# A macaron block on one core: key and query biases as a row of their weights, queries on the key path, and a new step order

## The chip, the cores and the metric

The kernel runs on one core of one Trainium2 chip. The metric is the device time of one execution in microseconds (us). A time quoted for a kernel is the median of several executions; the trace shows one profiled execution.

## The reference

The block is a feed-forward layer with a mixture of experts, a linear attention, and the same feed-forward layer again, each added to the running activations `x` of 4 batches of 512 tokens with 128 features:

```python
x = x + 0.5 * ffn(layernorm(x))
x = x + attention(layernorm(x))
x = x + 0.5 * ffn(layernorm(x))

# ffn: 8 experts, hidden 512, the best 2 of 8 by token
logits = (x @ gate_w + gate_b) / 0.9
probs  = softmax(top2(logits))
out    = sum_e probs[e] * (gelu(x @ w1[e] + b1[e]) @ w2[e] + b2[e])
out    = layernorm(out) * ln_g + ln_b

# attention: 16 heads of 64
q = x @ wq + bq;  k = x @ wk + bk;  v = x @ wv + bv
qm, km = elu(q) + 1, elu(k) + 1
y = (qm @ (km.T @ v)) / (qm . sum(km) + 1e-6)
out = y @ wo + bo
```

## The kernel before

There are five engines with a queue of their own each: TensorE (PE), VectorE (DVE), ScalarE (ACT), GpSimd (POOL) and SyncE (SP, which starts the transfers). Every engine walks the same list of steps, `ORDER`, a text at the top of the file, and issues in that order those steps in which it has a part. Semaphores order the engines against each other. So the place of a step in `ORDER` is its place in up to five queues at once, and a step that waits holds up all that stands behind it on its engine.

**The feed-forward layers.** One of the four batches is dense (batch 0 in the first layer, batch 3 in the second): 16 units, one for each expert and half of the batch. The other three batches are routed. POOL scatters their tokens by expert into the DRAM tensor `sorted` (steps `sc`, L1303, eight indirect transfers a batch), and they come back as 19 blocks of 256 rows (`ldx` by SP at L507, `tin` transposes them on PE at L602). A unit is `up` (PE L626, GELU by ACT at L826) and `down` (PE L645, the bias by DVE). The first layer runs its dense units first, and `tin.0.0` of the first block stands on PE after `down.0.13`. The last 11 blocks load weights by the plan (`ldw1`, `ldw2`). Afterwards POOL gathers the rows (`gat`, L1318).

**The routing of batches 1 to 3.** `stats` (DVE, then the reciprocal deviation `rstd` on POOL, L1252 and L1253), `norm` (DVE L961), `tr` (PE transposes, ACT copies), `lg` (logits on PE, L580), `glog` and `rank.0.1` (a chain of some 28 small DVE instructions for the three batches together), `pos.0.1` (PE L588 and L589, slots on DVE L1040 to L1043), then the scatters. The first scatter also waits until `sorted` is filled with zeros (`filled`), and the rank waits for the constants that the POOL step `marks` writes (`route_ready`). The POOL step `gain` (L1282) waits for `ln_loaded`, the loads of the gain and shift vectors.

**The attention**, batch by batch. `xT` transposes the normed tokens and splits them into a rounded part `xh` and the rest `xl`. `K` (L552 to L554) multiplies them with the split key weights `Ah`, `Al` in three products for each half of 1,024 columns, and a fourth product (L687) adds the key bias: `ones2`, two rows of ones, times `bkr`, the bias plus one split in two rows. So PSUM holds k + 1; ACT takes exp(k + 1 - 1) (L854), and DVE takes max(min(exp, 1), k + 1) (step `Kf`, L1180). `Q` has the three products alone; ACT adds the bias by column and makes exp and relu in four passes (L865, L866), and DVE adds them (`Qf`, L1192). The weights are split by POOL (`wsplit`, L1366 and L1367) out of `stage`, into which SP loads them, 128 rows of 4 KB each. `prep` (POOL) prepares the value fold and waits in its second part for the load of `wo`.

**SP's queue at the start.** The loads stand in the queue in this order: batch 0 of `x`, the small gate weights, expert 1, the expert biases, the other batches and experts, gain and shift, the five zero fills of `sorted` (L481, 7.9 MB), `wq` and `wk` (L483), `wo` (L484), the two rows of the key bias (L486). Only then come the steps of `ORDER`, the first of which is `ldx.0.0`.

Of the kernel before, what the change touches and what calls it, by code (L numbers as in the profile page):

```python
# [62 lines left out]
sc.0.1 down.0.14 regs.0.9 sc.0.2 sc.0.3 st.0.2 tin.0.1.C up.0.16 down.0.15 tin.0.2.C up.0.17 down.0.16 tin.0.3.C  # L63
ostats.0.0.0.2 up.0.18 bkrow down.0.17 tin.0.4.C ldx.0.7 regs.0.10 prep.0 up.0.19 st.0.3 down.0.18 ostats.0.0.2.4
ldx.0.8 tin.0.5.C up.0.20 down.0.19 tin.0.6.C up.0.21 down.0.20 tin.0.7.C regs.0.11 st.0.4 ldx.0.9 ldw1.0.8 regs.0.12
up.0.22 xsh.0.0 xsh.0.1 st.0.5 down.0.21 ldw2.0.8 ldx.0.10 ldw1.0.9 regs.0.13 fin.0.0.0.2 tin.0.8.C st.0.6 ldw2.0.9
ldx.0.11 up.0.23 ldw1.0.10 regs.0.14 st.0.7 ldw2.0.10 ldx.0.12 ldw1.0.11 down.0.22 regs.0.15 st.0.8 fin.0.0.2.4
ldw2.0.11 prep.1 prep.2 ldx.0.13 wsplit.0 tin.0.9.C up.0.24 down.0.23 ldw1.0.12 bvwo.A regs.0.16 tin.0.10.C up.0.25
down.0.24 tin.0.11.C st.0.9 ldw2.0.12 ldx.0.14 stats.1.0.0.4 up.0.26 ldw1.0.13 down.0.25 tin.0.12.C regs.0.17 up.0.27
down.0.26 st.0.10 wsplit.1 ldw2.0.13 ldx.0.15 tin.0.13.C up.0.28 ldw1.0.14 down.0.27 tin.0.14.C up.0.29 down.0.28  # L70
regs.0.18 st.0.11 ldw2.0.14 ldx.0.16 ldw1.0.15 st.0.12 ldw2.0.15 ldx.0.17 ldw1.0.16 st.0.13 ldw2.0.16 ldx.0.18
tin.0.15.C up.0.30 down.0.29 tin.0.16.C gat.0.1.0.2 wvT.A up.0.31 down.0.30 VW.0.A norm.1.0.0.4 tin.0.17.C up.0.32
down.0.31 VW.1.A ldw1.0.17 st.0.14 tin.0.18.C up.0.33 down.0.32 up.0.34 ldw2.0.17 ldw1.0.18 xT.0.C down.0.33 down.0.34
st.0.15 K.0.0 K.0.1 K.0.2 ldw2.0.18 Kf.0.0 Kf.0.1 K.0.3 gat.0.1.2.4 Kf.0.2 Kf.0.3 kv.0.0 kv.0.1 st.0.16 Q.0.0 Qf.0.0
st.0.17 st.0.18 comb.0.1 ostats.0.1.0.4 kvout.0 fin.0.1.0.4 kv.0.2 kv.0.3 Q.0.1 Qf.0.1 ksum.0 stats.1.1.0.4 Q.0.2
Qf.0.2 Q.0.3 Qf.0.3 G.0 norm.1.1.0.4 den.0 denz.0 xT.1.A z.0.0 z.0.1 z.0.2 out.0.0 z.0.3 gat.0.2.0.4 gat.0.3.0.4
comb.0.2 ostats.0.2.0.4 K.1.0 out.0.1 out.0.2 K.1.1 K.1.2 kv.1.0 Kf.1.0 xsh.0.2 fin.0.2.0.4 out.0.3 Kf.1.1 outc.0
K.1.3 kv.1.1 stats.1.2.0.4 Kf.1.2 Q.1.0 Kf.1.3 Qf.1.0 Q.1.1 kv.1.2 Q.1.2 norm.1.2.0.4 Qf.1.1 oT.0 stats.2.0.0.4 kv.1.3
Qf.1.2 xT.2.A Q.1.3 ksum.1 K.2.0 K.2.1 Qf.1.3 Kf.2.0 Kf.2.1 den.1 denz.1 kvout.1 K.2.2 Kf.2.2 norm.2.0.0.4 kv.2.0
K.2.3 kv.2.1 Kf.2.3 G.1 comb.0.3 tr.2.0.0.4.A lg.2.0.A glog.2.0 z.1.0 z.1.1 Q.2.0 Q.2.1 rank.2.0 kv.2.2 out.1.0 z.1.2  # L80
z.1.3 ostats.0.3.0.4 Qf.2.0 out.1.1 out.1.2 pos.2.0.A probs.2.0 xsh.0.3 Q.2.2 fin.0.3.0.4 Qf.2.1 stats.1.3.0.4 Qf.2.2
kv.2.3 ksum.2 out.1.3 oT.1 outc.1 sc.2.0 norm.1.3.0.4 kvout.2 Q.2.3 Qf.2.3 xT.3.A G.2 K.3.0 K.3.1 stats.2.1.0.4 Kf.3.0
den.2 Kf.3.1 K.3.2 K.3.3 denz.2 kv.3.0 kv.3.1 norm.2.1.0.4 tr.2.1.0.4.A Kf.3.2 Kf.3.3 lg.2.1.A glog.2.1 z.2.0 z.2.1
kv.3.2 z.2.2 Q.3.0 z.2.3 Qf.3.0 out.2.0 out.2.1 Q.3.1 Q.3.2 outc.2 rank.2.1 Qf.3.1 out.2.2 out.2.3 pos.2.1.A probs.2.1
Q.3.3 oT.2 stats.2.2.0.4 sc.2.1 Qf.3.2 Qf.3.3 kv.3.3 norm.2.2.0.4 kvout.3 denz.3 ksum.3 den.3 tr.2.2.0.4.A lg.2.2.A
glog.2.2 rank.2.2 pos.2.2.A sc.2.2 z.3.0 G.3 ldx.2.0 ldx.2.1 z.3.1 z.3.2 out.3.0 outc.3 z.3.3 ldx.2.2 probs.2.2
plan.2.A out.3.1 out.3.2 out.3.3 ldx.2.3 tin.2.0.C tin.2.1.C ldx.2.4 st.2.0 ldx.2.5 regs.2.8 oT.3 stats.2.3.0.4 up.2.0
st.2.1 ldx.2.6 regs.2.9 tin.2.2.C st.2.2 ldx.2.7 norm.2.3.0.4 up.2.1 down.2.0 tin.2.3.C up.2.2 down.2.1 tin.2.4.C
up.2.3 down.2.2 tr.2.3.0.4.C tin.2.5.C up.2.4 down.2.3 regs.2.10 st.2.3 xsh.2.0 xsh.2.1 lg.2.3.C glog.2.3 ldx.2.8
rank.2.3 regs.2.11 tin.2.6.C st.2.4 up.2.5 down.2.4 ldx.2.9 ldw1.2.8 regs.2.12 tin.2.7.C st.2.5 ldw2.2.8 ldx.2.10  # L90
up.2.6 down.2.5 tin.2.8.C ldw1.2.9 up.2.7 regs.2.13 st.2.6 down.2.6 tin.2.9.C up.2.8 ldw2.2.9 ldx.2.11 ldw1.2.10
down.2.7 regs.2.14 tin.2.10.C st.2.7 ldw2.2.10 ldx.2.12 ldw1.2.11 regs.2.15 st.2.8 up.2.9 ldw2.2.11 ldx.2.13 ldw1.2.12
regs.2.16 st.2.9 ldw2.2.12 ldx.2.14 down.2.8 ldw1.2.13 xsh.2.2 regs.2.17 st.2.10 tin.2.11.C up.2.10 ldw2.2.13 ldx.2.15
down.2.9 tin.2.12.C up.2.11 down.2.10 ldw1.2.14 regs.2.18 tin.2.13.C st.2.11 ldw2.2.14 up.2.12 down.2.11 tin.2.14.C
up.2.13 down.2.12 tin.2.15.C ldx.2.16 up.2.14 down.2.13 tin.2.16.C ldw1.2.15 st.2.12 ldw2.2.15 probs.2.3 ldx.2.17
ldw1.2.16 st.2.13 ldw2.2.16 ldx.2.18 up.2.15 down.2.14 tin.2.17.C up.2.16 down.2.15 ldw1.2.17 tin.2.18.C up.2.17
# [1322 lines left out]
```

## Time and profile before

| what | value |
|---|---|
| median of 3 runs | 514.41 us (513.2 to 519.17) |
| the profiled execution's own time | 515.23 us |
| its span, first to last instruction | 513.5 us |
| mean granted TensorE clock | 0.939 |
| TensorE busy | 457.1 us (89%) |
| VectorE, ScalarE, GpSimd busy | 247.0, 210.9, 209.9 us |
| bytes moved | 46.71 MB |

The page's time is 1.7 us over the span, and the profiled execution lies 0.8 us above the median. The granted clock is 1.0 at 2.4 GHz and 0.5 at 1.2 GHz. An engine's busy time says nothing about which stage it fell in; for that the trace was read stage by stage.

### The profile page before, as it was taken

Reading aid. Unit: us, or ns where it says so; the run is one execution under the profiler, and the core shown is the slowest. Engines: PE = TensorE matmul, PEld = TensorE weight load, DVE = VectorE, ACT = ScalarE, POOL = GpSimd, SP = SyncE. Lnnn points to the kernel's source line nnn. Section 1 sums busy time; section 2 is a strip of 40 time slices with the busy share of each in tenths; the row PEclk is TensorE's granted clock in tenths of the full one; section 3 lists DMA queues with packets and bytes.
Section 4 is the critical chain, followed back from the end, with each engine's and each line's share of the span. In section 5 each row is a group of like instructions: output and inputs, shape, how many; then the busy total and the mean of one; then the engine's idle time right before and its main releaser. Section 6 shows DMA issues by size and latency. Waiting matters only on the chain.

```text
span 513.5 us, 8055 instructions
## 1 busy us (share of the span) xinstructions
PE 457.1 (89%) x2673; PEld 365.6 (71%) x2673; DVE 247.0 (48%) x706; ACT 210.9 (41%) x488; POOL 209.9 (41%) x314
## 2 busy tenths in 40 slices
...
DMA packets 54367, 46.71 MB, mean 91 GB/s; under 512 B 4739, under 2 KB 47796, under 8 KB 53686
## 3 DMA queue, kind: packets, MB, share of 16 engines
...
q10 hardware_dynamic: 754, 0.55, 0.3%
q8 instruction: 22, 0.36, 0.3%
q14 instruction: 19, 0.16, 0.1%
...
## 4 chain that ended last, share of the span: by engine, by line
PE 62%; DVE 9%; POOL 8%; issue 6%; SPq 5%; DMA 5%; ACT 3%; DVEq 0%; POOLq 0%; ACTq 0%
PE psA L626 16%; PE psB L645 16%; PE psC L757 5%; POOL sorted L1303 4%; PE psB L706 4%; PE psA L552 4%; POOL got L1318 3%; PE psA L687 3%; PE psA L553 2%; PE psA L554 2%; PE psC L739 2%; DMA wr<-in_L_ffn_w_dram 2%; PE psA L727 2%; PE psA L748 1%; DVE qm L1192 1%
## 5 line engine op out<-in xcount | busy, mean ns | idle before, releaser
L826 ACT ACTIVATE R<-psA,cols 128x256 f32<-128x256 f32 x192 | 75.1, 475 | 79.2 <-PE psA L626 79.1
L645 PEld LDWEIGHTS psB<-W,R 128*128 128x128 f32 x768 | 94.0, 194 | 5.6 <-ACT R L826 3.0
L645 PE MATMUL psB<-W,R 128*128 128x128 f32 x768 | 94.7, 277 | 2.2 <-ACT R L826 2.2
L1318 POOL DMA_INDIRECT got<-sorted,slots x48 | 46.4, 966 | 107.8 <-DMA sorted<-ysb 92.8
L626 PE MATMUL psA<-xTd,W 128*128 128x256 f32 x256 | 66.2, 406 | 0.0
L626 PEld LDWEIGHTS psA<-xTd,W 128*128 128x128 f32 x256 | 49.9, 205 | 6.5
L1252 POOL TENSOR_SCALAR ve<-mv 128x4 f32<-128x4 f32 (+1 forms) x23 | 9.8, 426 | 100.2 <-DVE mv L924 99.7
L826 ACT ACTIVATE R<-psA,b1o 128x256 f32<-128x256 f32 x88 | 34.5, 475 | 31.3 <-PE psA L626 31.3
L645 PEld LDWEIGHTS psB<-wr,R 128*128 128x128 f32 x352 | 42.5, 192 | 1.0
L626 PE MATMUL psA<-xsT,wr 128*128 128x256 f32 x176 | 41.9, 381 | 1.5 <-DMA wr<-in_L_ffn_w_dram 1.5
L645 PE MATMUL psB<-wr,R 128*128 128x128 f32 x352 | 42.7, 275 | 0.0
L1098 DVE TENSOR_TENSOR ysb<-psB,b2r 128x256 f32<-128x256 f32 x22 | 9.3, 423 | 64.5 <-PE psB L645 64.5
L1107 DVE TENSOR_TENSOR yd<-psB,b2all 128x256 f32<-128x256 f32 x32 | 13.5, 422 | 48.7 <-PE psB L645 48.4
L626 PEld LDWEIGHTS psA<-xsT,wr 128*128 128x128 f32 x176 | 31.7, 190 | 5.5 <-issue 2.1
L865 ACT ACTIVATE X<-psA,cols 128x512 f32<-128x512 f32 x32 | 22.2, 692 | 32.6 <-PE psA L554 29.5
L854 ACT ACTIVATE X<-psA,less 128x1024 f32<-128x1024 f32 x16 | 17.8, 1114 | 39.9 <-PE psA L687 39.9
L1180 DVE SCALAR_TENSOR_TENSOR km<-X,psA 128x1024 f32<-128x1024 f32 x16 | 19.5, 1221 | 25.8 <-ACT X L854 13.4
L757 PE MATMUL psC<-qm,Gs 128*128 128x512 f32 x64 | 31.1, 625 | 0.0
L626 PE MATMUL psA<-xsT,W 128*128 128x256 f32 x128 | 30.4, 380 | 0.0
L706 PE MATMUL psB<-km,xn 128*128 128x512 f32 x64 | 30.2, 602 | 0.0
L1303 POOL DMA_INDIRECT sorted<-xn,slots x24 | 23.5, 978 | 14.0 <-DVE slots L1043 7.0
L1303 POOL DMA_INDIRECT sorted<-tokr,slots x24 | 23.7, 987 | 8.3 <-issue 6.8
...
## 6 DMA issues: line engine op xcount, KB each, us to landing
...
got<-sorted,slots POOLq DMA_INDIRECT x48, 2.5
```

The costliest lines, as they stand in the source:

```text
L552: nc.tensor.matmul(o, ah, bh, start=start, stop=False)
L626: last = nc.tensor.matmul(ps(st)[:, c * ROWS:(c + 1) * ROWS], w[:, c * P:(c + 1) * P], src, start=True, stop=True)
L645: last = nc.tensor.matmul(bank(g)[:, t * P:(t + 1) * P], hid[:, g % 2, c * ROWS + t * P:c * ROWS + (t + 1) * P], w[:, c, :], start=(c == 0 ...
L687: last = nc.tensor.matmul(ps(st)[:, cs], ones2[:, :], bkr[:, cs], start=False, stop=True)
L706: last = nc.tensor.matmul(psB[:, j, :], xn[:, ti, :], km[:, ti % 2, j * BANK:(j + 1) * BANK], start=(i == 0), stop=(i == ST - 1))
L757: last = nc.tensor.matmul(psC[:, 1, :], Gs[:, c, :], qm[:, c, :], start=(c == 0), stop=(c == HP - 1))
L826: last = nc.scalar.activation(hid[:, g % 2, cs], ps(st)[:, cs], ACT.Gelu, bias=bias)
L854: nc.scalar.activation(X[:, fslot(k), :], ps(st), ACT.Exp, bias=less1[:, :]).then_inc(X_ready, 1)
L865: nc.scalar.activation(X[:, fslot(k), cs], ps(st)[:, cs], ACT.Exp, bias=bias)
L1180: nc.vector.scalar_tensor_tensor(km[:, ti % 2, :], X[:, fslot(k), :], 1.0, ps(("K", n, i)), ALU.min, ALU.max)\
L1303: nc.gpsimd.indirect_dma_start(out=xs[:, :], out_offset=bass.IndirectOffsetOnAxis(ap=slots[:, k, ST * c + t:ST * c + t + 1], axis=0), in_= ...
L1318: nc.gpsimd.indirect_dma_start(out=got[:, c % 2, k, t, :], out_offset=None, in_=xs[:, :], in_offset=bass.IndirectOffsetOnAxis(ap=slots[:, ...
```

## The change

1. **Bias rows.** The normed tokens sum to zero over their features, so one feature can be given up: row 0 of the `wq` and `wk` weights is subtracted from the other 127 rows, and the freed row holds the bias. `stage` is loaded in two parts (rows 1 to 127 of the weight, and the bias as row 0), and a third load writes weight row 0 into 127 rows of the buffers `row0` (the tiles `Gs` and `kxT`). POOL subtracts (one more 128x1024 instruction for each weight) and scales row 0 by 1/16 (one more 1x1024 instruction). `xh` and `xl` get 16 in row 0, by ACT's scale and bias and by a maximum on DVE. `ones2`, `bkr`, the step `bkrow` and the fourth product of `K` are gone.
2. **Queries on the key path.** `Q` is one exp pass on ACT, and `Qf` takes max(min(exp, 1), q + 1) with q + 1 from PSUM.
3. **SP's queue.** `gw` and `gb` come after expert 1 and the expert biases; the fills stand between the loads of experts 5 to 7; gain and shift come after the fills; then SP waits for `row0_ready`, which POOL raises within `marks`, and loads the six parts of `wq` and `wk`, and `wo`.
4. **The order.** Units of the dense batch come before the routing of the other batches; `bias.A` is first on PE; `gain` stands ahead of `stats.0.3` and `marks`; `consts`, `prep` and `wsplit` stand behind the scatters; the attention steps are interleaved in another way.

```diff
@@ ORDER (its beginning and the steps behind the scatters) @@
-stats.0.0.0.2 stats.0.0.2.4 norm.0.0.0.2 norm.0.0.2.4 tr.0.0.0.2.C stats.0.1.0.4 norm.0.1.0.4 tr.0.0.2.4.C
-tr.0.1.0.4.C lg.0.0.C marks glog.0.0 rank.0.0 lg.0.1.C stats.0.2.0.4 bias.A stats.0.3.0.4 probs.0.0 norm.0.2.0.4
-up.0.0 up.0.1 down.0.0 glog.0.1 norm.0.3.0.4 consts up.0.2 down.0.1 tr.0.2.0.4.C up.0.3 down.0.2 tr.0.3.0.4.C lg.0.2.C
-glog.0.2 lg.0.3.C glog.0.3 rank.0.1 up.0.4 down.0.3 up.0.5 down.0.4 up.0.6 ldx.0.0 pos.0.1.C probs.0.1 down.0.5 up.0.7
-down.0.6 up.0.8 ldx.0.1 down.0.7 up.0.9 down.0.8 up.0.10 down.0.9 gain up.0.11 down.0.10 up.0.12 plan.0.C down.0.11
-up.0.13 down.0.12 ldx.0.2 ldx.0.3 up.0.14 down.0.13 tin.0.0.C up.0.15 ldx.0.4 st.0.0 ldx.0.5 regs.0.8 st.0.1 ldx.0.6
...
+stats.0.0.0.2 stats.0.0.2.4 bias.A norm.0.0.0.2 norm.0.0.2.4 tr.0.0.0.2.C tr.0.0.2.4.C lg.0.0.C glog.0.0 rank.0.0
+up.0.0 probs.0.0 up.0.1 stats.0.1.0.4 stats.0.2.0.4 gain norm.0.1.0.4 ldx.0.0 down.0.0 up.0.2 down.0.1 up.0.3
+stats.0.3.0.4 norm.0.2.0.4 tr.0.1.0.4.C marks down.0.2 up.0.4 down.0.3 up.0.5 lg.0.1.C glog.0.1 norm.0.3.0.4
+tr.0.2.0.4.C down.0.4 lg.0.2.C glog.0.2 ldx.0.1 tr.0.3.0.4.C lg.0.3.C glog.0.3 up.0.6 rank.0.1 pos.0.1.C probs.0.1
+sc.0.1 sc.0.2 sc.0.3 xsh.0.0 ldx.0.2 down.0.5 up.0.7 plan.0.C down.0.6 up.0.8 down.0.7 up.0.9 consts down.0.8 up.0.10
+down.0.9 up.0.11 down.0.10 ldx.0.3 up.0.12 down.0.11 up.0.13 down.0.12 prep.0 up.0.14 down.0.13 tin.0.0.C up.0.15
+down.0.14 ldx.0.4 st.0.0 ldx.0.5 regs.0.8 tin.0.1.C up.0.16 st.0.1 prep.1 ldx.0.6 down.0.15 regs.0.9 st.0.2 ldx.0.7
+regs.0.10 st.0.3 wsplit.0 ldx.0.8 regs.0.11 st.0.4 wsplit.1 tin.0.2.C up.0.17 down.0.16 tin.0.3.C up.0.18 down.0.17
...
@@ SP @@
             load_expert(4)
-            load_expert(5)
-            sp.dma_start(x[:, 3 * ST:, :], x_v[:, 3 * ST:, :]).then_inc(x_loaded[3], 16)
-            load_expert(6)
-            load_expert(7)
-            sp.dma_start(gain[:, :], ln_g.partition_broadcast(P)).then_inc(ln_loaded, 16)
-            sp.dma_start(shift[:, :], ln_b.partition_broadcast(P)).then_inc(ln_loaded, 16)
             sp.wait_ge(zeros_ready, 1)
...
-            for a, b in ((0, 24), (24, 48), (48, 72), (72, 96), (96, per)):
-            for u in range(2):
-                sp.dma_start(stage[:, u, :], att_w[u]).then_inc(aw_loaded[u], 16)
+            fill(0, 24)
+            load_expert(5)
+            fill(24, 48)
+            load_expert(6)
+            fill(48, 72)
+            load_expert(7)
+            fill(72, 96)
+            fill(96, per)
+            sp.dma_start(gain[:, :], ln_g.partition_broadcast(P)).then_inc(ln_loaded, 16)
+            sp.dma_start(shift[:, :], ln_b.partition_broadcast(P)).then_inc(ln_loaded, 16)
+            sp.wait_ge(row0_ready, 1)
+            for u, b in enumerate((bq, bk)):
+                sp.dma_start(stage[1:P, u, :], att_w[u][1:P, :]).then_inc(aw_loaded[u], 16)
+                sp.dma_start(stage[0:1, u, :], b.rearrange("h m -> (h m)").rearrange("(a n) -> a n", a=1)).then_inc(aw_loaded[u], 16)
+                sp.dma_start(row0[u][1:P, :], att_w[u][0, :].partition_broadcast(P - 1)).then_inc(aw_loaded[u], 16)
             sp.dma_start(wo_sb[:, :, :], wo.rearrange("(c j) m d -> (j m) c d", j=2)).then_inc(wo_loaded, 16)
-            for u in range(2):
-                sp.dma_start(bk2[u:u + 1, :], bk.rearrange("h m -> (h m)").rearrange("(a n) -> a n", a=1)).then_inc(bk_loaded, 16)
@@ PE, step K @@
-                        split3(ps(st)[:, cs], xh[:, n % 2, ts_], xl[:, n % 2, ts_], Ah[:, 1, cs], Al[:, 1, cs], True, False)
-                        last = nc.tensor.matmul(ps(st)[:, cs], ones2[:, :], bkr[:, cs], start=False, stop=True)
+                        last = split3(ps(st)[:, cs], xh[:, n % 2, ts_], xl[:, n % 2, ts_], Ah[:, 1, cs], Al[:, 1, cs], True, True)
@@ ACT, steps xT and Q @@
-                    nc.scalar.copy(xh[:, n % 2, :], ps(st)[:, 0:TOK]).then_inc(axh_ready, 1)
-                elif kind == "K":
+                    if n == 0:
+                        act.wait_ge(aw_ready, 2)
+                    nc.scalar.activation(xh[:, n % 2, :], ps(st)[:, 0:TOK], ACT.Identity, bias=row_add[:, :], scale=row_keep[:, :])\
+                        .then_inc(axh_ready, 1)
+                elif kind in ("K", "Q"):
...
-                    for q in range(2):
-                        cs = slice(q * BANK, (q + 1) * BANK)
-                        bias = cols[:, 32 + 2 * j + q:33 + 2 * j + q]
-                        nc.scalar.activation(X[:, fslot(k), cs], ps(st)[:, cs], ACT.Exp, bias=bias)
-                        last = nc.scalar.activation(R[:, fslot(k), cs], ps(st)[:, cs], ACT.Relu, bias=bias)
@@ DVE, step Qf @@
-                    nc.vector.scalar_tensor_tensor(dst, X[:, fslot(k), :], 1.0, R[:, fslot(k), :], ALU.min, ALU.add)\
+                    nc.vector.scalar_tensor_tensor(dst, X[:, fslot(k), :], 1.0, ps(("Q", n, i)), ALU.min, ALU.max)\
                         .then_inc(feature_ready, 1)
@@ POOL, steps marks and wsplit @@
+                    nc.gpsimd.memset(row_keep[:, :], 1.0)
+                    nc.gpsimd.memset(row_add[:, :], 0.0)
+                    link(nc.gpsimd.memset(row_max[:, :], FAR))
+                    nc.gpsimd.memset(row_keep[0:1, :], 0.0)
+                    nc.gpsimd.memset(row_add[0:1, :], ROW0)
+                    nc.gpsimd.memset(row_max[0:1, :], ROW0)
+                    for u in range(2):
+                        nc.gpsimd.memset(row0[u][0:1, :], -1.0)
                     link(nc.gpsimd.engine_nop())
+                    pool.engine_nop().then_inc(row0_ready, 1)
...
-                    pool.wait_ge(aw_loaded[u], 16)
+                    pool.wait_ge(aw_loaded[u], 48)
+                    link(nc.gpsimd.tensor_tensor(stage[:, u, :], stage[:, u, :], row0[u], ALU.subtract))
+                    link(nc.gpsimd.tensor_scalar(stage[0:1, u, :], stage[0:1, u, :], 1.0 / ROW0, 1.0, ALU.mult, ALU.mult))
```

## Rows read from the trace of the kernel before

**Rows 1.** The windows view by stage: busy time and count of each engine, clock, transfers

```profile
19.00:84.60 65.60, 58.89 (x375) 54.41 (x374) 33.15 (x130) 24.88 (x63) 40.58 (x55) 0.92 0.47 182
84.60:170.60 86.00, 85.19 (x579) 79.83 (x579) 19.13 (x56) 43.92 (x105) 19.03 (x18) 0.97 0.47 135
170.60:369.30 198.70, 172.69 (x789) 100.50 (x788) 136.18 (x312) 72.96 (x144) 105.96 (x90) 0.92 0.06 20
```

**Rows 2.** The timeline of TensorE: a K step, a wait, a Q step

```profile
170.57 0.48 PE L552 MATMUL psA<-Ah,xh 128*128 128x512 f32 x1
...
173.18 0.50 PE L552 MATMUL psA<-Ah,xh 128*128 128x512 f32 x1
...
203.42 3.64 PE L739 MATMUL psC<-qm,ksum 128*32 128x256 f32 x32 [4.75 <-DVE qm L1192]
...
326.75 0.39 PE L552 MATMUL psA<-xh,Ah 128*128 128x512 f32 x1
...
328.11 3.59 PE L757 MATMUL psC<-qm,Gs 128*128 128x512 f32 x8
```

**Rows 3.** Groups by line and shape: busy, mean ns of one, idle before, releaser

```profile
L1192 DVE SCALAR_TENSOR_TENSOR qm<-X,R 128x1024 f32<-128x1024 f32 x16 | 21.0, 1319 | 8.7 <-ACT R L866 8.7
L1180 DVE SCALAR_TENSOR_TENSOR km<-X,psA 128x1024 f32<-128x1024 f32 x16 | 19.5, 1221 | 25.8 <-ACT X L854 13.4 <-PE psB L706 10.4 <-POOL kt L1382 1.4
L854 ACT ACTIVATE X<-psA,less 128x1024 f32<-128x1024 f32 x16 | 17.8, 1114 | 39.9 <-PE psA L687 39.9
L866 ACT ACTIVATE R<-psA,cols 128x512 f32<-128x512 f32 x32 | 22.2, 694 | 0.0
```

**Rows 4.** The timeline of TensorE: the slots' product and the first block

```profile
47.89 0.36 PE L588 MATMUL psC<-got,below 128*128 128x96 f32 x2
...
84.63 0.66 PE L602 MATMUL psC<-ident,xsb 128*128 128x128 f32 x2 [6.02 <-DMA xsb<-sorted]
```

**Rows 5.** The timeline of GpSimd: marks' first and last, a memset, gain, scatters, first split

```profile
13.05 0.21 POOL L1262 MEMSET below<- 128x128 f32 x1
...
16.77 0.19 POOL L1277 TENSOR_SCALAR_AFFINE_SELECT first_row<-first_row 128x8 f32<-128x8 f32 x1
...
22.92 1.01 POOL L1253 TENSOR_TENSOR rstd<-ve,half 128x4 f32<-128x4 f32 x1
23.88 0.95 POOL L1325 MEMSET kt<- 128x1024 f32 x1
...
42.73 0.32 POOL L1282 TENSOR_SCALAR gain<-gain 128x128 f32<-128x128 f32 x1
...
50.48 1.24 POOL L1303 DMA_INDIRECT sorted<-xn,slots  x1 [7.03 <-DVE slots L1043]
...
115.68 2.36 POOL L1367 TENSOR_TENSOR Al<-X,Ah 128x1024 fp32r<-128x1024 f32 x1
```

**Rows 6.** The timeline of VectorE: a norm, the rank's first and last

```profile
28.28 1.69 DVE L961 TENSOR_SCALAR xn<-x,mv,rstd 128x128 f32<-128x128 f32 x4
...
37.56 0.19 DVE L972 TENSOR_TENSOR got<-psC,gb 128x32 f32<-128x32 f32 x1 [1.56 <-PE psC L580]
...
43.12 0.17 DVE L1016 COPY carry<-got 128x8 f32<-128x8 f32 x1
```

**Rows 7.** Transfers by line: KB of each, median us from issue to landing

```profile
X<-in_L_attn_wq_dram SPq DMA_DIRECT2D x1, 512.0 KB, 20.0
km<-in_L_attn_bk_dram SPq DMA_DIRECT2D x2, 4.0 KB
rows<-in_L_attn_bv_dram ACTq DMA_DIRECT2D x1, 4.0 KB
```

**Rows 8.** The timeline of SP's queue: when the load of wq is issued

```profile
22.06 1.14 SPq L483 DMA_DIRECT2D X<-in_L_attn_wq_dram  x1
```

**Rows 9.** The windows view in 2 us: the last two numbers are transfer share and GB/s

```profile
32.00:34.00 2.00, 2.00 (x17) 1.92 (x16) 0.00 (x0) 1.14 (x4) 1.64 (x4) 1.00 1.01 430
```

**Rows 10.** The chain in order of time: the first block's load (start, us)

```profile
82.36 2.13 DMA xsb<-sorted
```

More of the change, by code:

```diff
@@ L35 @@
 FAR = -3.0e38
+ROW0 = 16.0
 WARM_UP = 12
@@ L62 @@
-up.0.13 down.0.12 ldx.0.2 ldx.0.3 up.0.14 down.0.13 tin.0.0.C up.0.15 ldx.0.4 st.0.0 ldx.0.5 regs.0.8 st.0.1 ldx.0.6
[L63 to L96, printed above, removed]
@@ new lines @@
+down.0.27 tin.0.14.C up.0.29 st.0.11 ldw2.0.14 ldx.0.16 ldw1.0.15 st.0.12 ldw2.0.15 ldx.0.17 ldw1.0.16 down.0.28
+st.0.13 ldw2.0.16 tin.0.15.C ldx.0.18 up.0.30 down.0.29 ldw1.0.17 tin.0.16.C norm.1.0.0.4 up.0.31 down.0.30 tin.0.17.C
+up.0.32 down.0.31 st.0.14 tin.0.18.C up.0.33 down.0.32 up.0.34 down.0.33 xT.0.C down.0.34 gat.0.1.0.2 K.0.0 K.0.1
+K.0.2 Kf.0.0 K.0.3 kv.0.0 Kf.0.1 gat.0.1.2.4 Kf.0.2 kv.0.1 Q.0.0 Q.0.1 kv.0.2 Kf.0.3 Qf.0.0 Qf.0.1 comb.0.1
+ostats.0.1.0.4 kv.0.3 Q.0.2 ksum.0 ldw2.0.17 Qf.0.2 Q.0.3 fin.0.1.0.4 Qf.0.3 ldw1.0.18 stats.1.1.0.4 st.0.15 denz.0
@@ new lines @@
+rank.2.0 Q.2.0 Qf.2.0 out.1.0 z.1.2 out.1.1 kv.2.2 pos.2.0.A probs.2.0 kv.2.3 fin.0.3.0.4 Q.2.1 out.1.2 Qf.2.1 Q.2.2
+stats.1.3.0.4 Qf.2.2 kvout.2 ksum.2 z.1.3 Q.2.3 norm.1.3.0.4 Qf.2.3 outc.1 out.1.3 oT.1 stats.2.1.0.4 xT.3.A G.2 K.3.0
+norm.2.1.0.4 Kf.3.0 K.3.1 Kf.3.1 den.2 denz.2 K.3.2 K.3.3 Kf.3.2 Kf.3.3 ldx.2.0 kv.3.0 kv.3.1 z.2.0 z.2.1 z.2.2
+out.2.0 ldx.2.1 ldx.2.2 tr.2.1.0.4.A z.2.3 lg.2.1.A Q.3.0 Q.3.1 glog.2.1 rank.2.1 outc.2 Qf.3.0 ldx.2.3 ldx.2.4 Qf.3.1
+out.2.1 out.2.2 sc.2.0 out.2.3 pos.2.1.A st.2.0 oT.2 stats.2.2.0.4 Q.3.2 Q.3.3 probs.2.1 Qf.3.2 ksum.3 Qf.3.3 sc.2.1
@@ new lines @@
+kv.3.2 den.3 norm.2.2.0.4 tr.2.2.0.4.A ldx.2.5 denz.3 kv.3.3 lg.2.2.A glog.2.2 rank.2.2 G.3 regs.2.8 st.2.1 kvout.3
+pos.2.2.A probs.2.2 ldx.2.6 regs.2.9 sc.2.2 z.3.0 z.3.1 out.3.0 out.3.1 z.3.2 z.3.3 outc.3 plan.2.A st.2.2 out.3.2
+out.3.3 tin.2.0.C oT.3 stats.2.3.0.4 norm.2.3.0.4 xsh.2.0 tin.2.1.C up.2.0 ldx.2.7 regs.2.10 tin.2.2.C up.2.1 st.2.3
+down.2.0 tin.2.3.C up.2.2 down.2.1 tin.2.4.C xsh.2.1 tr.2.3.0.4.C up.2.3 down.2.2 tin.2.5.C up.2.4 down.2.3 lg.2.3.C
+glog.2.3 rank.2.3 tin.2.6.C ldx.2.8 xsh.2.2 probs.2.3 up.2.5 down.2.4 tin.2.7.C up.2.6 down.2.5 tin.2.8.C regs.2.11
```

98 lines of the change are left out of this document (48 added, 50 removed).

## The prediction

> **What bounds the kernel now.** I cut the span first at its three turning points with the windows view: dense units up to 84.6 us, routed blocks up to 170.6, attention up to 369.3 [rows 1]. In the blocks TensorE is busy 85.2 of 86.0 us, in the attention 172.7 of 198.7, in the dense stage 58.9 of 65.6. So TensorE bounds the kernel, and a gain is worth its face value only where TensorE gets fewer instructions or waits less. Then I read the timeline of TensorE for those waits. The one that decides this case stands at the first block: its transposes stand idle for 6.0 us until the load `xsb` lands [rows 4]. The reader should follow that wait back: `xsb` is issued when the scatters have landed and takes 2.1 us [rows 10]; GpSimd's first scatter starts at 50.5, after the slots [rows 5]; these follow the product at 47.9 [rows 4]. Anything that holds up this load moves all that follows: dense work that comes sooner cannot fill the gap, because TensorE's queue has `tin.0.0` in it after `down.0.13`, as before.
>
> **The bias product of K.** A K step runs from 170.57 to 173.18, 2.61 us; a Q step, the same six products, from 326.75 to 328.11, 1.36 us [rows 2]. The two bias products thus cost 1.25 us a step, and 16 steps [rows 3] make 20.0 us. They lie on TensorE in a stage where it is busy 87% of the time.
>
> **Queries on the key path.** A Q step now keeps ScalarE busy for four passes of 0.69 us, about 2.8; the key form is one pass of 1.11 us, and `Qf` goes from 1.32 to the 1.22 us of `Kf` [rows 3]. This lies beside TensorE except where TensorE waits for the last `Qf`, which it does once for 4.75 us [rows 2]. PSUM now comes free after `Qf` (1.11 + 1.22 = 2.33 us) instead of after ScalarE (2.8), which is no loss while VectorE is on time; it is busy 136 of 199 us [rows 1]. I take 3 us for it and for the new order of the attention. Together the attention gives back 23 us. The bounds: 28, if the 4.75 us wait goes and others with it; 12, if the shorter K leaves TensorE waiting for VectorE and the gathers, whose lengths do not change. The new form of `xT` costs what it did to within a tenth of a us, four times, and is left out.
>
> **More work on GpSimd.** Each `wsplit` gets one more 128x1024 instruction of 2.4 us [rows 5] and one of about 1 us. With `consts` and `prep` it now stands behind the scatters. Its cover is the time until the fold in the late blocks, some 40 us after the first one; I cost it at nothing. Without that cover TensorE would wait at the fold for `prep.2`, for at most these 7 us.
>
> **The scatters start later.** The step `gain` now stands on GpSimd ahead of the `rstd` of batch 3 and of `marks`, and it waits for gain and shift, which SP now issues behind the fills. SP's transfers land in their order: `wq`, issued at 22.06 behind the fills, takes 20.0 us and lands at 42.06 [rows 7, 8]. Gain and shift take the place just ahead of it. At 430 GB/s [rows 9] its own 524 KB are 1.2 us, so they land at 40.8. From there, by durations of before: gain and shift 0.8 (41.6), `rstd` of batch 3 with its `ve` 1.3 (42.9), `norm` 1.7 (44.6) [rows 5, 6], transpose, copy and logits 2.7 (47.3, an estimate by the pace of the same steps), `glog.0.3` and the rank from 37.56 to 43.29, 5.7 (53.0) [rows 6], then from the product to the first scatter 50.48 - 47.89 = 2.6 (55.6) [rows 4, 5]. That is 5.1 us later than now. All the extra dense work ahead of it on TensorE hides none of it, since the chain runs over GpSimd and VectorE. The bounds are -4, if gain lands early (the scatters wait for the fills in any case), and +8.
>
> **The six loads.** This is the term that decides. `marks` begins at 42.9 and takes 3.9 us up to the `first_row` select; the two 1x1024 memsets add about 0.95 each and six small ones 0.6 [rows 5], so `row0_ready` comes at 49.3 and the first load starts at about 50. Four of the six loads have 127 rows of 4 KB, 520 KB each. Every large load of the kernel has 128 rows today, which sixteen engines can share evenly; 430 GB/s [rows 9] is 26.9 GB/s for each. 127 is a prime. If a transfer is only ever cut into equal shares of rows, all of it goes to one engine, and takes 520 / 26.9 = 19.3 us; four take 77.4. If it is spread over sixteen, four take 4.8. No row of before shows such a shape. The nearest are the loads of 1 and 8 rows: the listing has no landing time for them, while it has one for `wq` with its 128 rows [rows 7], so at least their completion is counted in another way. That, with the arithmetic, makes me take one engine. The Trainium skill, "DMA: Bandwidth & Descriptors", section "Why a DMA increments its semaphore by 16 and not by 1", says that a transfer runs on the largest number of engines up to 16 that divides the slowest dimension of both sides, and names 127 partitions as a case that gets one. By this rule the sum is the one below, by a spread over sixteen it is the first rival's; no row here shows which.
>
> What waits behind them: `ldx.0.0` stands in SP's queue behind these loads, and a part of it must come through the same engine. The 24 scatters put 24 x 64 KB / 16 = 98 KB on that engine in the same time, 3.7 us; `wo` adds its share, 1.2 us. So the engine is free at 50.0 + 77.4 + 3.7 + 1.2 = 132.3, and `xsb` lands 2.1 us later, at 134.4, instead of 84.6 now: 49.8 us later. The scatters' own delay (88 instead of 82) vanishes in it. TensorE stands still for all of it, since its dense units are done by about 86. GpSimd waits in `prep.1` for `wo` and needs some 17 us more for the splits, done at about 151; the first that needs them, the fold, stands ten blocks of 3.7 us behind `tin.0.0`. The bounds of the loads: an engine by itself may be somewhat faster or slower than one of sixteen at full load, 18 to 22 us a load, which makes 44 to 60 us.
>
> **The sum.** 513.5 (span) + 49.8 - 23 = 540.3. The profiled execution's time is 1.7 us over its span, so 542.0; the median of the runs lies 0.8 below the profiled one, so 541 us, 5% slower. From the first block to the end of the blocks and in the second feed-forward layer I change nothing.
>
> **Rivals.**
> - *The loads are shared by sixteen engines* (faster): the four then land by 55, long before the scatters do. The first block is late by the 5.1 us of `gain` alone: 514.4 + 5.1 - 23 = 496.5. For it speaks that all loads in the trace with a landing time are quick; against it, the missing landing times of the odd shapes. The point from which it decides: `ldx.0.0` can be issued at 82.4 + 5.1 = 87.5 at the soonest, so loads of less than (87.5 - 50) / 4 = 9.4 us each cost nothing. Chance 0.14.
> - *One engine, and the attention gives back little* (slower still): K's products go, and TensorE waits for VectorE and for the gathers of batches 1 to 3 instead. 12 instead of 23 makes 552; with loads of 22 us, 562. For it: VectorE is busy 136 of 199 us, and its in-order queue has the gathered batch ahead of the last `Qf`. Against it: the 16 K steps of the trace run back to back. Chance 0.17.
> - *One engine, but `gain` doesn't hold up `marks`*: the loads then start right behind the fills at 41, nine us sooner: 532. Against it: GpSimd's queue is in order, and the fills are 7.9 MB. Chance 0.12.
>
> **How the numbers follow.** The forecast of 541 has 0.55, with 530 to 552 as its own range; with the two rivals that have one engine too this is 0.84 for slower by over 1%. That is about what a measurement of this kernel tells from no change. Faster by over 1% has the 0.14 of the first rival; 0.02 is left for within 1%, a load on a few engines. The range goes from 526 to 562, the bounds of the one-engine cases (44 to 60 us of delay, 12 to 28 us of gain); it leaves out the first rival and the tails, about 0.2.
>
> **What would show it.** In the profile of the changed kernel: L687 gone and K steps of about 1.4 us; `Qf` at 1.22; the small GpSimd instructions of `gain` near 41 and the first scatter near 55.6; the transposes of the first block near 134 with some 45 us of idle time before them, ended by `xsb`; the transfer share in that stretch near 1/16. If these transposes run near 90, the load term is wrong and the time is near 496. If they run near 134 and the time is far from 541, the attention's term is wrong.

## The result and the profile after

The changed kernel takes 550.77 us (median of 5, 547.77 to 552.31), the kernel before 514.41: 1.068 times as long, with a 95% interval of 1.063 to 1.074. The forecast was 541 us, slower, by one-engine loads ahead of the first block. The trace shows an execution of 547.77 us with a span of 546.0. First the windows by stage, cut at the turning points of this trace (columns as in [rows 1]: stretch, length, busy time of TensorE, its weight loads, VectorE, ScalarE, GpSimd, granted clock, transfer share, GB/s):

```profile
19.00:84.60 65.60, 54.42 (x348) 50.33 (x347) 27.95 (x111) 20.86 (x54) 32.72 (x125) 0.87 0.40 158
84.60:136.70 52.10, 1.31 (x13) 1.15 (x12) 2.15 (x3) 1.19 (x4) 14.97 (x26) 0.54 0.13 45
136.70:221.00 84.30, 84.30 (x579) 79.37 (x579) 20.14 (x53) 44.05 (x105) 21.24 (x18) 0.98 0.49 137
221.00:398.00 177.00, 151.60 (x756) 94.81 (x755) 134.92 (x313) 53.55 (x96) 99.84 (x90) 0.95 0.07 22
398.00:546.00 148.00, 130.45 (x887) 120.70 (x886) 51.35 (x175) 66.44 (x172) 36.42 (x42) 0.98 0.33 94
```

The second row is new: 52.1 us in which TensorE works 1.3 us. Where before the blocks began at 84.6 [rows 1], nothing can begin here. Against that the attention has become 21.7 us shorter (198.7 to 177.0), the blocks 1.6 (85.9 to 84.3), and the last stage 3.8 longer (144.2 to 148.0): 52.1 - 21.7 - 1.6 + 3.8 = 32.6, but for rounding the difference of the spans (546.0 - 513.5 = 32.5). The waits of TensorE (us in total, times, longest) and its timeline name the cause:

```profile
PE psC L611 <- DMA xsb<-sorted: 51.6, 2, 50.8
PE psC L580 <- DVE xn L955: 8.8, 2, 8.0
PE psA L561 <- DVE km L1166: 4.6, 3, 2.7
```

```profile
43.95 1.09 PE L580 MATMUL psC<-ident,xn 128*128 128x128 f32 x4 [8.04 <-DVE xn L955]
...
53.48 0.43 PE L597 MATMUL psC<-got,below 128*128 128x96 f32 x2 [2.37 <-DVE carry L1010]
...
136.70 0.66 PE L611 MATMUL psC<-ident,xsb 128*128 128x128 f32 x2 [50.79 <-DMA xsb<-sorted]
```

The load `xsb` that cost 6.0 us of waiting before [rows 4] now costs 50.8. The slots' product, 47.89 before, runs at 53.48. What lies between the two is in the timeline of SP's queue, start and us of each issue:

```profile
48.38 0.31 SPq L492 DMA_DIRECT2D X<-in_L_attn_wq_dram  x1
48.74 7.65 SPq L493 DMA_DIRECT2D X<-in_L_attn_bq_dram  x1
56.43 0.73 SPq L494 DMA_DIRECT2D Gs<-in_L_attn_wq_dram  x1
57.20 21.53 SPq L492 DMA_DIRECT2D X<-in_L_attn_wk_dram  x1
78.78 20.88 SPq L493 DMA_DIRECT2D X<-in_L_attn_bk_dram  x1
99.70 1.19 SPq L494 DMA_DIRECT2D kxT<-in_L_attn_wk_dram  x1
100.93 19.55 SPq L495 DMA_DIRECT2D wo_sb<-in_L_attn_wo_dram  x1
120.59 22.51 SPq L516 DMA_DIRECT2D xsb<-sorted  x5
```

Before, the issue of `wq` took 1.14 us [rows 8]. Here SP itself is held for some 20 us again and again, about the 19.3 us that the forecast gave one 127-row load, and `xsb` isn't even issued before 120.6. Then it lands only 16.0 us after its issue, where it took 2.1 before [rows 10], as the chain in order of time shows:

```profile
120.59 15.97 DMA xsb<-sorted
```

Two windows of 4 us inside the gap show how fast the loads run (last two columns: transfer share, GB/s):

```profile
100.00:104.00 4.00, 0.00 (x0) 0.00 (x0) 0.00 (x0) 0.00 (x0) 1.69 (x3) 0.50 0.06 27
116.00:120.00 4.00, 0.00 (x0) 0.00 (x0) 0.00 (x0) 0.00 (x0) 0.00 (x0) 0.50 0.06 26
```

A share of 0.06 is one of sixteen engines, and 26 to 27 GB/s is a sixteenth of the 430 GB/s of [rows 9]. So what is moved in these windows is moved at the rate of one engine. The rule that the forecast weighed, from the Trainium skill, "DMA: Bandwidth & Descriptors", section "Why a DMA increments its semaphore by 16 and not by 1" (127 rows go to a single engine), agrees with these two rows.

GpSimd's timeline shows why the loads start only at 48.4, and the groups by line show the new query path:

```profile
40.47 0.30 POOL L1277 TENSOR_SCALAR gain<-gain 128x128 f32<-128x128 f32 x1 [20.37 <-DMA shift<-in_L_ffn_ln_b_dram]
...
41.60 1.02 POOL L1239 TENSOR_TENSOR rstd<-ve,half 128x4 f32<-128x4 f32 x1
...
48.38 0.19 POOL L1272 TENSOR_SCALAR_AFFINE_SELECT first_row<-first_row 128x8 f32<-128x8 f32 x1
...
56.14 1.23 POOL L1298 DMA_INDIRECT sorted<-xn,slots  x1 [3.35 <-DVE slots L1037]
```

```profile
L861 ACT ACTIVATE X<-psA,less 128x1024 f32<-128x1024 f32 x32 | 35.7, 1115 | 61.3 <-PE psA L563 61.3
L1178 DVE SCALAR_TENSOR_TENSOR qm<-X,psA 128x1024 f32<-128x1024 f32 x16 | 19.4, 1218 | 7.8 <-ACT X L861 5.2 <-PE psC L764 1.4 <-DVE got L1119 0.8
```

GpSimd stands for 20.4 us in `gain` until `shift` has landed; the `rstd` of batch 3 and `marks` stand behind it, as forecast. The queries now have the one ScalarE pass of 1.115 us, and `Qf` has fallen from 1319 [rows 3] to 1218 ns.

### The profile page after: what moved, and what is told of

Same layout as the page of the kernel before. It is cut to its first block, busy times and chain, and to the rows that moved or that the text cites. A ratio compares the mean times of both kernels' runs of the same rounds, so it can differ in the third digit from the quotient of the medians.

```text
span 546.0 us, 7953 instructions
## 1 busy us (share of the span) xinstructions
PE 437.6 (80%) x2641; PEld 360.1 (66%) x2641; DVE 247.9 (45%) x703; ACT 191.5 (35%) x440; POOL 210.8 (39%) x324
## 4 chain that ended last, share of the span: by engine, by line
PE 38%; SPq 22%; POOL 15%; DMA 8%; issue 7%; DVE 6%; ACT 2%; POOLq 0%; DVEq 0%; ACTq 0%
PE psB L654 12%; PE psA L635 11%; POOL got L1313 8%; SPq L493 5%; SPq L492 4%; PE psC L764 4%; SPq L495 4%; DMA xsb<-sorted 3%; DMA shift<-in_L_ffn_ln_b_dram 3%; POOL sorted L1298 3%; PE psB L713 2%; PE psA L561 2%; PE psA L563 1%; PE psA L562 1%; SPq L478 1%
## 5 line engine op out<-in xcount | busy, mean ns | idle before, releaser
L861 ACT ACTIVATE X<-psA,less 128x1024 f32<-128x1024 f32 x32 | 35.7, 1115 | 61.3 <-PE psA L563 61.3
L611 PE MATMUL psC<-ident,xsb 128*128 128x128 f32 x76 | 14.9, 278 | 52.4 <-DMA xsb<-sorted 51.6
L611 PEld LDWEIGHTS psC<-ident,xsb 128*128 128x128 f32 x76 | 9.5, 144 | 53.7 <-issue 53.6
L1238 POOL TENSOR_SCALAR ve<-mv 128x4 f32<-128x4 f32 (+1 forms) x23 | 4.7, 204 | 97.5 <-DVE mv L918 96.8
L813 ACT COPY xsT<-psC 128x256 f32<-128x256 f32 x38 | 14.2, 373 | 68.4 <-PE psC L611 68.4
L764 PE MATMUL psC<-qm,Gs 128*128 128x512 f32 x64 | 33.9, 670 | 1.8 <-DVE qm L1199 1.8
```

Source lines behind the costliest of these rows:

```text
L611: last = nc.tensor.transpose(ps(st)[:, t * P:(t + 1) * P], xsb[:, b % XS_SLOTS, t, :], ident[:, :])
L764: last = nc.tensor.matmul(psC[:, 1, :], Gs[:, c, :], qm[:, c, :], start=(c == 0), stop=(c == HP - 1))
L861: nc.scalar.activation(X[:, fslot(k), :], ps(st), ACT.Exp, bias=less1[:, :]).then_inc(X_ready, 1)
```

## The experiments

Two questions stood open: whether the loads are really the whole of the delay, and by what means the attention became shorter. The time of the first block and the lengths of stages below are read from TensorE's timeline (first `xsb` transposes; first K product; first `up` of the second feed-forward layer). Medians are compared with medians, stages with stages of the profiled executions. A stage comes from one execution, and where a kernel ran several times the profiled one lies 0.1 to 5.6 us below the median (for the kernel before 0.8 above), so a difference of one or two us in a stage is not secure. Each ratio is to executions of the kernel before taken beside that run (medians 514.40 to 515.87).

### Loads of 128 rows

```diff
-sp.dma_start(stage[1:P, u, :], att_w[u][1:P, :])
-sp.dma_start(stage[0:1, u, :], bias)
-sp.dma_start(row0[u][1:P, :], att_w[u][0, :].partition_broadcast(P - 1))
+sp.dma_start(stage[:, u, :], att_w[u])
+sp.dma_start(km[0:1, u, :], bias)
+sp.dma_start(row0[u][:, :], att_w[u][0, :].partition_broadcast(P))
```

The bias goes to row 0 of `km`, and the scaling of row 0 on GpSimd takes it from there. The two memsets of `row0`'s first row in `marks` are gone, so the first load starts 1.9 us sooner (46.45 instead of 48.38). All else is the changed kernel.

> The changed kernel, but its four large loads have 128 rows: the whole of wq and wk into the stage, weight row 0 into all 128 rows, and the bias into row 0 of a tile that is idle then (km), from which the existing one-row instruction takes it. Bytes, queue order, waits and GpSimd instruction count stay. Theory (127 rows go through one engine, 19.4 us each): the loads are over by about 55, the first block is set by the scatters, its transposes start near 91 instead of 136.7, and the time falls by about 46 us to 505. Rival A (what is slow is that one 4 KB row of DRAM is read over and over by the broadcast): the two broadcast loads stay slow and the stage loads do not, transposes near 98 or later, 512 or more. Rival B (the wait for row0_ready or SP's issue is what costs): transposes stay near 137, 545 to 551.

Measured: 502.44 us, 0.977 of before (0.972 to 0.982). SP's queue, and the first block on TensorE:

```profile
46.45 0.33 SPq L492 DMA_DIRECT2D X<-in_L_attn_wq_dram  x1
46.81 0.34 SPq L493 DMA_DIRECT2D km<-in_L_attn_bq_dram  x1
47.20 0.35 SPq L494 DMA_DIRECT2D Gs<-in_L_attn_wq_dram  x1
...
48.76 0.43 SPq L495 DMA_DIRECT2D wo_sb<-in_L_attn_wo_dram  x1
```

```profile
90.48 0.66 PE L611 MATMUL psC<-ident,xsb 128*128 128x128 f32 x2 [3.30 <-DMA xsb<-sorted]
```

One row more in each of four loads makes the first block 46.2 us sooner and the kernel 48 us faster. All issues take 0.3 to 0.4 us. That is the theory (91 and 505), and neither rival. What stays of the delay is 90.5 - 84.6 = 5.9 us, the net term of `gain` (forecast 5.1).

### 122 rows and 5 rows

Each 127-row load is cut in two, rows 1 to 122 and the last five.

> The changed kernel, but each of the four loads of 127 rows is cut into 122 and 5 rows. Theory (equal shares of rows over the largest fitting number of engines): 122 rows go to two engines, 122 x 4 KB / 2 at 26.9 GB/s is 9.3 us each, 37 us for four; the first block's transposes start near 94, ending the wait for these loads only just after the scatters' own. If every odd shape goes to one engine: near 137. If it is spread over all sixteen: near 91, as with 128 rows.

Measured: 511.52 us in a single execution, the first block at 96.7 (the theory said near 94). SP's queue and the first block:

```profile
57.03 10.64 SPq L493 DMA_DIRECT2D X<-in_L_attn_wk_dram  x2
...
68.59 10.75 SPq L496 DMA_DIRECT2D kxT<-in_L_attn_wk_dram  x2
```

```profile
96.71 0.66 PE L613 MATMUL psC<-ident,xsb 128*128 128x128 f32 x2 [9.50 <-DMA xsb<-sorted]
```

The stalls of SP are 10.7 us instead of 21, half. So it isn't the odd start at row 1 that counts, but the number of rows: 122 is twice a prime. The rule of the Trainium skill cited above ("DMA: Bandwidth & Descriptors", the same section: the largest number up to 16 that divides the rows) makes this two engines, and the halved stall agrees.

### Only the repeated row in 127 rows

The two weight loads have 128 rows again; the two that repeat weight row 0 keep 127.

> The changed kernel, but only the two stage loads have 128 rows; the two broadcast loads keep 127. Theory (19.4 us for each load of 127 rows, whatever it reads): two of four are left, the first block's transposes start 38.8 us sooner than in the changed kernel, near 98, and the time is near 512. Rival A (the repeated reading of one row is slow): the broadcasts alone hold the block, near 137.

Measured: 514.66 us in a single execution, first block at 101.00 with 14.6 us of idle time ahead. Half of the loads leave 10.5 us over the run with 128 rows, not half of 46: the delay only counts from where the loads outlast the scatters, the point that the first rival of the forecast worked out. The theory said 98 and 512. Its rival falls: the two loads that still repeat one row do not hold the block at 137, and the two that read different rows cost 35.7 us of the 46 (136.7 to 101.0). `wo` shows again how SP is held:

```profile
62.06 22.05 SPq L495 DMA_DIRECT2D wo_sb<-in_L_attn_wo_dram  x1
```

### The gain step behind the scatters

The run with 128-row loads, and in `ORDER`:

```diff
-... stats.0.2.0.4 gain norm.0.1.0.4 ...
-... sc.0.1 sc.0.2 sc.0.3 xsh.0.0 ...
+... stats.0.2.0.4 norm.0.1.0.4 ...
+... sc.0.1 sc.0.2 sc.0.3 gain xsh.0.0 ...
```

> As the kernel with loads of 128 rows, and the GpSimd step gain moved behind the scatters (ahead of the first shift of x). Theory (gain holds up rstd of batch 3, norm, rank and the scatters): TensorE's idle time of 8 us near 36 us goes, the first scatter starts near 45 instead of 56 (the fills are down near 41), the first block near 80, and the time is about 11 us below the kernel with 128 rows, near 494. Rival (another wait of the same place takes over, the fills or the rank): the first scatter stays at 50 or later and the gain is under 6 us.

Measured: 496.94 us, 0.965 of before (0.961 to 0.968); slots' product at 43.36, first block at 80.33. The step `gain` thus holds up the slots' product by 10 us (53.31 in the run with 128-row loads), twice its term in the forecast. That term was right as a net: without `gain` the new order brings the slots' product 4.5 us sooner than before, and this gain had not been seen. Of the 11 us expected below the run with 128-row loads, the profiled executions show all (spans 500.6 and 489.6), the medians only half (502.44 and 496.94): the profiled execution is the shortest of the five.

The same move in the changed kernel with its 127-row loads:

> The changed kernel with one step moved: gain and shift behind the scatters, the 127-row loads as they are. Theory (the loads fill one engine for 77 us from the moment that the fills let them; the gain only sets that moment): the loads start about 9 us sooner, first block at 126 to 129 instead of 136.7, some 538 to 543 us. Rival (the gain's lateness adds nothing to a path that the loads hold): first block at 135 to 137, 547 to 552 us.

```profile
124.81 0.66 PE L610 MATMUL psC<-ident,xsb 128*128 128x128 f32 x2 [48.09 <-DMA xsb<-sorted]
```

Measured: 539.00 us in a single execution. The first load is issued at 31.61 instead of 48.38, and the block comes 11.9 us sooner, more than the theory's 8 to 11 (126 to 129). The third rival of the forecast was thus sound in its mechanism (nine us sooner, 532); what kept it from coming true was the in-order queue of GpSimd, as the text said against it.

### The attention: products and queries taken apart

K's bias products taken away from the kernel before, which then leaves out the bias of the keys:

```diff
-split3(..., Ah[:, 1, cs], Al[:, 1, cs], True, False)
-last = nc.tensor.matmul(ps(st)[:, cs], ones2[:, :], bkr[:, cs], start=False, stop=True)
+last = split3(..., Ah[:, 1, cs], Al[:, 1, cs], True, True)
```

> The kernel before with one thing taken away: K's two bias products a step, 32 of them (so the bias of the keys is left out of what is computed). It disputes the size of the term of 20 us, apart from everything else. Theory (TensorE bounds the attention, the products cost 1.25 us a step and lie in the open): K steps of about 1.4 us, the attention shorter by 13 to 20 us than its 198.7, the rest as before, 495 to 502 us. Rival (the shorter K leaves TensorE waiting for VectorE, for the features and for the gathers): the attention loses less than 6 us, 508 to 514 us, and new idle time ahead of z, kv or xT shows where it went.

Measured: 506.38 us, 0.984 of before (0.980 to 0.988), attention 189.2 us. Neither expectation: it loses 9.5 us, between 6 and 13; by the medians it is 8.8 (515.20 to 506.38). The K step itself did shrink as the theory said. Half a K step, three products and one bias product, runs from 171.86 to 173.18 before (1.32 us; its end is in [rows 2]); here the three products take 0.70 us. First a group and two starts of before, then the same place without the bias products:

```profile
L687 PE MATMUL psA<-bkr,ones 2*128 2x512 f32 x32 | 15.8, 493 | 0.0
```

```profile
171.86 0.50 PE L552 MATMUL psA<-Ah,xh 128*128 128x512 f32 x1
...
172.76 0.49 PE L687 MATMUL psA<-bkr,ones 2*128 2x512 f32 x1
```

```profile
170.49 0.40 PE L552 MATMUL psA<-Ah,xh 128*128 128x512 f32 x1
...
171.19 0.39 PE L552 MATMUL psA<-Ah,xh 128*128 128x512 f32 x1
```

So one bias product holds TensorE for 0.62 us, more than the 0.49 us of its own line, since the products ahead of it and behind it also take longer from start to start. Counted so over the stage, the K steps fall from 43.3 to 24.0 us, by 19.3. Where the other half of that went is worked out below the table.

Then the queries on the key path as well (the query bias is left out too), still in the old order but for seven steps:

> The run above with the queries on the key path too (one Exp pass on ScalarE, the minimum and maximum on VectorE straight from PSUM, no query bias, which is left out of what is computed as the key bias is); the order is the old one but for seven steps that move a little ahead, since PSUM now comes free behind Qf. It tells the Q path from the K product. Theory (3 us for the Q path and the order together, mostly the 4.75 us wait for the last Qf): 1 to 5 us less than the run above. Rival 1 (ScalarE off the path, VectorE reading PSUM becomes the wait): no gain or up to 4 us longer. Rival 2 (most of the 21.7 us that the attention gave back comes from the queries): more than 8 us less than the run above.

Measured: 511.90 us, 0.994 (0.991 to 0.997), attention 194.8. The query path, with its seven moved steps, makes the stage 5.6 us **longer** (5.5 by the medians). The theory falls; the first rival has it, and it costs more than that rival said.

The full new arithmetic with 128-row loads, in the order of before:

> The change as in the run of 128-row loads (bias rows in the weights, both paths changed, no one-engine load), but the steps in the order of before, less the bias step and with the same seven small moves. It tells the new order from the new arithmetic. Theory (the order's part is small in the attention; ahead of the blocks the new order loses by the early gain; in the second feed-forward layer it loses 3 to 4 us): first block at 84 to 87, attention 176 to 181, second feed-forward part 144, in all 491 to 499 us. Rival (the new order is what makes the attention shorter): attention 188 or more, 502 us or more.

Measured: 512.88 us, 0.995 (0.992 to 0.998), first block at 82.8, attention again 194.8, last stage 144.2. The rival has it. The forecast's view that the order is the small part of the attention falls here: the same arithmetic takes 176.8 us in the new order (the run with 128-row loads). Why, show VectorE, ScalarE and TensorE of this kernel in one stretch of it:

```profile
322.63 1.22 DVE L1177 SCALAR_TENSOR_TENSOR qm<-X,psA 128x1024 f32<-128x1024 f32 x1
326.05 0.19 DVE L1033 TENSOR_TENSOR small<-psA,small 128x32 f32<-128x32 f32 x1 [2.20 <-PE psA L597]
...
327.31 1.22 DVE L1177 SCALAR_TENSOR_TENSOR qm<-X,psA 128x1024 f32<-128x1024 f32 x1
```

```profile
322.25 1.11 ACT L860 ACTIVATE X<-psA,less 128x1024 f32<-128x1024 f32 x1 [0.24 <-PE psA L562]
```

```profile
325.63 0.39 PE L597 MATMUL psA<-small,ones 128*128 128x32 f32 x2
328.59 0.50 PE L560 MATMUL psA<-xh,Ah 128*128 128x512 f32 x1 [2.57 <-DVE qm L1177]
```

ScalarE is done with the query's exp at 323.4. Under the old path the PSUM slot would be free then. On the key path it is free only after `Qf`, and `Qf` stands in VectorE's queue behind the slots of the routing, which wait for TensorE's product of 325.6. So `Qf` starts at 327.3, and the next Q step on TensorE, which needs the slot, waits 2.6 us. Eight waits on `qm`, all but one for a slot, make 10.8 us in this stage (0.26 to 2.57 us each); in the same order with the old query path there are two of 2.8 us together, neither for a slot, and in the changed kernel three of 1.4. There `Q.3.2` stands behind `pos.2.1`, with its `Qf`, and no slot of a query is held while VectorE waits for the routing.

The fourth corner, the old arithmetic and the old queue of SP in the new order; `gain` stands behind the scatters, and the step `prep` waits for them:

> The fourth corner of a square: the arithmetic of before (K's bias products, queries on their old path, no extra loads) in the new order, with the step of gain and shift behind the scatters so that it holds nothing up. The other corners have their attention at 198.7 us (old, old), 194.8 (new arithmetic, old order) and 176.8 to 177.5 (both new). Theory A (the two work only together: under the new order TensorE bounds the stage, so the 15.8 us of products come back in the open): attention 188 to 195 us, 502 to 511 us in all. Theory B (the order alone does it, because what it removes is waiting for VectorE and the products then lie beside that): attention 178 to 184 us, 493 to 500 us. Dense part as in the run with gain moved: first block at 80 to 81.

Measured: 513.75 us, 0.996 (0.994 to 0.998), attention 196.6. Theory B falls, and theory A is right on the sign but said 188 to 195: the order by itself is worth no more than 2.1 us in the attention, hardly more than such a comparison can tell.

Last, in the best kernel (below), two products a K step put back, against zeros:

> The run before this one (128-row loads, gain moved, last part in the order of before), with two products of two rows put back into each K step, here with a right side of zeros, so that they only cost time. It tells what the K products and the query path are worth apart under the new order. Theory A (under the new order the products lie in the open and the query path is small): attention from 177.9 to 191 to 195 us, so 13 to 17 us for the products and 2 to 6 us for the query path out of the 19 us between both corners of the new order; 504 to 508 us. Theory B (the query path on VectorE and ScalarE is the larger part): attention 180 to 186 us, 493 to 499 us.

Measured: 501.19 us, 0.973 (0.969 to 0.978), attention 188.4, between the two expectations. The whole square, with TensorE's busy time from the windows view over the stage:

| K's products | queries | order | attention, us | TensorE busy | TensorE idle |
|---|---|---|---|---|---|
| with | old | old (before) | 198.7 | 172.7 | 26.0 |
| without | old | old | 189.2 | 156.9 | 32.2 |
| without | key path | old | 194.8 | 157.4 | 37.4 |
| with | old | new | 196.6 | 172.4 | 24.2 |
| with (zeros) | key path | new | 188.4 | 169.5 | 18.9 |
| without | key path | new (best) | 177.9 | 154.1 | 23.8 |
| without | key path | new (changed kernel) | 177.0 | 151.6 | 25.4 |

The rows of the windows behind the table, in its order from the second row to the sixth (the first is in [rows 1], the last with the result):

```profile
169.03:358.18 189.15, 156.94 (x757) 99.86 (x756) 138.98 (x312) 72.92 (x144) 107.34 (x90) 0.91 0.07 21
169.41:364.18 194.77, 157.42 (x758) 99.58 (x756) 137.12 (x312) 53.44 (x96) 100.20 (x90) 0.90 0.07 20
165.60:362.22 196.62, 172.41 (x789) 100.24 (x788) 132.55 (x313) 72.77 (x144) 104.92 (x90) 0.94 0.07 19
164.50:352.88 188.38, 169.51 (x788) 98.40 (x787) 130.92 (x312) 53.64 (x97) 99.89 (x90) 0.95 0.07 20
164.68:342.56 177.88, 154.10 (x755) 96.48 (x755) 134.00 (x312) 53.83 (x97) 99.98 (x90) 0.93 0.07 21
```

The products are worth 9.5 us in the one order and 10.5 in the other. In the old order the K steps give back 19.3 us, and TensorE works 15.8 us less: some 3.5 us go where other products take longer, above all the Q steps, two of which run at a granted clock of 0.50 from 192.7 to 197.0 (a product every 0.43 us, where the kernel before needs 0.23). Then 6.2 us come back as idle time: the waits for `km` go from 0.9 to 7.4 us. First the wait of before, then those of the kernel without the products:

```profile
PE psA L580 <- DVE km L1180: 0.9, 1, 0.9
```

```profile
PE psA L571 <- DVE km L1179: 3.4, 2, 2.0
PE psA L552 <- DVE km L1179: 3.2, 4, 1.1
PE psA L580 <- DVE km L1179: 0.8, 1, 0.8
```

The query path costs 5.6 us in the old order and gives 8.2 in the new one. (The 8.2 is between the fourth row and the fifth, which differ in the bias rows too; in the old order these cost nothing, 194.8 with and without.) The new order gives 2.1 us to the old arithmetic and 17 to the new.

### The best version

The run with gain moved, and from the first block of the second feed-forward layer on the order of before:

> The run with 128-row loads and gain moved, and from the first block of the second feed-forward layer on the steps in the order of before. Theory (the new order of that stage costs 3 to 4 us, by the output steps that come late): first up product to end 144 to 145 us instead of 147.2, 493 to 495 us as a median, ratio to before about 0.959. Rival (the stage is longer because the attention hands over less finished work, whatever the order behind it): 147 us again, 497 us.

Measured: 490.64 us, 0.953 of before (0.949 to 0.957), last stage 144.2 us, as with the old order throughout (144.2), where the new order has 147.2 to 148.6. So what the last stage had lost is the order's, and this kernel is 4.7% faster than the one before, with every part of the change in it but the row count, the place of `gain`, and the new order of the last stage. By the stages it is 3.0 us ahead of the run with gain moved, by the medians 6.3; the rest is not explained.

## Why the prediction was right in direction and 10 us short

Its mechanism and its largest term stood. 550.77 lies in the range, 9.8 us over the value; 5.7 us of that are in the span (546.0 against 540.3: 2.3 from the loads, 1.3 from the attention, 3.8 from the last stage, less 1.6 in the blocks), the other 4.1 between span and median. The lower end of the range, 526, lies below what the stated bounds give (513.5 + 44 - 28 + 0.9 = 530.4).

- **The six loads** (49.8 us forecast, 52.1 measured): confirmed, by the share of 0.06 and by the 128-row run. The start was 48.4 instead of about 50. From there to the first block it took 88.3 us instead of 84.4; with the forecast's 3.7, 1.2 and 2.1 us for the rest, that is an estimate of 20.3 us a load instead of 19.3, inside the bounds of 18 to 22. That SP would be held as well was not foreseen.
- **The scatters** (first scatter at 55.6 forecast, 56.14 measured; gain free at 41.6, `rstd` there at 41.60): the chain was followed rightly. That it is late by 10 and early by 4.5, and not late by 5, the sum could not show.
- **The bias product** (20.0 us forecast): its size on TensorE was right, 19.3 us by the starts of the products; that all of it comes through to the time was wrong. 9.5 to 10.5 do, since TensorE then waits for VectorE and other products take longer. The text had named the bound (VectorE's lengths do not change) and then took the full value. It also read the 16 K steps as running back to back; in the trace all four of a batch do so in batch 0 alone (170.57 to 181.1); in batch 1, for one, the products with `Gs` stand between two of them (220.99 to 224.13).
- **Queries and order** (3 us forecast): this is the step that failed. The passage "no loss while VectorE is on time; it is busy 136 of 199 us" judges an in-order queue by its busy share. It is on time in the new order only (waits for `qm` of 1.4 us there, 10.8 in the old). The two together are worth 2.1 + 8.2 = 10.3 us; the order alone gives 2.1, and the query path alone costs 5.6.
- **The attention as a whole** (-23 forecast, -21.7 measured): right by luck: two errors nearly cancel, 10 us too much for the products and 7 too little for queries and order. Without the experiments the sum would have passed as proof of its terms.
- **The last stage** (0 forecast, +3.8 measured): left unread. Its new order costs TensorE waits ahead of `down` in the late units (1.78 us for `yd` at 503.9, 1.95 for `R` at 516.7, where the kernel before has one, of 1.11 us at 473.6), which is 2.6 of the 3.8, and the old order gives 144.2 back.
- **The splits on GpSimd** at no cost: right; TensorE's waits name no such release at the fold, though the splits end at 153.3 and not at 151.
- **Span to median**: the forecast took the profiled execution 0.8 us above the median, as before. Here it is 3.0 below, and 5.6 below in the run with gain moved. In both the profiled execution has the highest granted clock of its five (0.909 against 0.894 to 0.900; 0.952 against 0.944 to 0.948). Why the clock differs between executions stays open.
